# A four-layer graph stack on eight cores: test steps and weight conversions moved between stages

### Which function is being tuned?

```python
def _L0_gnn_ref(x, Coefficient2, A):            # called with (x, adj, adj); x is 2048 x 512
    adj = adjacent_mat((A + A.T) * 0.5)         # + identity, scaled by the degrees
    return (Coefficient2 @ adj) @ x
def _L2_gnn_ref(input, adj, ...):
    ...
    support = jax.nn.relu(jnp.matmul(x / act_delta, weight_q / wgt_delta) * act_delta * wgt_delta)
    support_q = _act_quant(support, act_alpha2, bit)
    output = jnp.matmul(adj / adj_scaling_factor, support_q / support_delta)
    return output * adj_scaling_factor * support_delta
def _L3_gnn_ref(sent_embed, adj_tensor, W_q, b_q, W_k, b_k, W_v, b_v):
    q, k, v = (sent_embed @ W.T + b for W, b in ...)
    spare_z = scale * (q @ k.T) * adj_tensor
    spare_z = jnp.where(spare_z == 0.0, -10000.0, spare_z)
    return jax.nn.relu(jax.nn.softmax(spare_z, axis=1) @ v)
x = _layernorm(x + _L0_gnn_ref(x, adj, adj))
x = _layernorm(x + _L1_gnn_ref(x, adj, ...))    # attention over listed pairs
x = _layernorm(x + _L2_gnn_ref(x, adj, ...))
x = _layernorm(x + _L3_gnn_ref(x, adj, ...))
```

### Which lines change?

- Test steps 0, 1 and 2 stand beside the first product, steps 3 to 11 in the first nine tiles of the second, one a tile, then 12 and 13, and 14 and 15, in a tile each.
- Rows 12 and 13, and 14 and 15, share a slot: two transfers fill one slot, and it is free when the second of them has been used.
- In the first product, `first_out(i)` and `symmetric` now come ahead of `v2_low(i)`, and `scaled` behind it; the low halves of tiles 8 and 9 come behind the sums of tiles 9 and 10.
- The high and low halves of `W_q` (`weight_high(1, .)`, `weight_low(1, .)`) are no longer made in the last tiles of the second product: ScalarE makes the high ones behind the first turned tile of the third, VectorE the low ones behind `bias_pair`.

```diff
--- before.py
+++ after.py
@@ -59,11 +59,10 @@
 
 T_BANKS, CI_BANK = (4, 5), 2
 
-CHECKS_FIRST = {10: 0, 11: 1, 13: 2, 14: 3}
-
-CHECKS_SECOND = [(n,) for n in range(4, 14)] + [(14, 15)]
-WEIGHTS_AT = (12, 12, 14, 14)
-WEIGHT_PARTS = ((0, 0), (0, 1), (1, 0), (1, 1))
+CHECK_UNITS = tuple((n,) for n in range(12)) + ((12, 13), (14, 15))
+
+CHECKS_FIRST = {10: 0, 11: 1, 13: 2}
+WEIGHTS_AT = 12
 VERDICT_AT = 4
 CHOICE_AT = 11
 Q_AT = 2
@@ -282,23 +281,31 @@
 
     def landed(n):
 
-        return 16 * sum(2 if i < T else 1 for i in range(n % SLOTS, n + 1, SLOTS))
+        return 16 * sum(2 if i < T else len(CHECK_UNITS[(i - T) // 2]) for i in range(n % SLOTS, n + 1, SLOTS))
 
     CHECK = T
-    LOADS = CHECK + 2 * T
+    LOADS = CHECK + 2 * len(CHECK_UNITS)
+    FIRST_UNITS = len(CHECKS_FIRST)
+    unit_of = {i: u for u, unit in enumerate(CHECK_UNITS) for i in unit}
+
+    def slot_part(i, plain):
+
+        u = unit_of[i]
+        at = i * P if i == CHECK_UNITS[u][0] else 0
+        return stage[(CHECK + 2 * u + plain) % SLOTS][:, at:at + N - i * P]
 
     def turned_slot(i):
-        return stage[(CHECK + 2 * i) % SLOTS][:, i * P:N]
+        return slot_part(i, 0)
 
     def plain_slot(i):
-        return stage[(CHECK + 2 * i + 1) % SLOTS][:, i * P:N]
+        return slot_part(i, 1)
 
     def slot_free(n):
 
         if n < T:
             return [("row_sum", n + 1), ("B_made", n + 1)]
-        i, plain = divmod(n - CHECK, 2)
-        return [("miss" if plain else "asym", i + 1)]
+        u, plain = divmod(n - CHECK, 2)
+        return [("miss" if plain else "asym", CHECK_UNITS[u][-1] + 1)]
 
     SECOND, THIRD = HT, HT + T
 
@@ -358,11 +365,12 @@
                     sp.dma_start(x[:, n, :], a["x"][n * P:(n + 1) * P, :]).then_inc(arrived, 16)
                 else:
 
-                    i, plain = divmod(n - CHECK, 2)
-                    if plain:
-                        sp.dma_start(plain_slot(i), a["adj"][i * P:(i + 1) * P, i * P:N]).then_inc(arrived, 16)
-                    else:
-                        sp.dma_start(turned_slot(i), a["adjT"][i * P:(i + 1) * P, i * P:N]).then_inc(arrived, 16)
+                    u, plain = divmod(n - CHECK, 2)
+                    for i in CHECK_UNITS[u]:
+                        if plain:
+                            sp.dma_start(plain_slot(i), a["adj"][i * P:(i + 1) * P, i * P:N]).then_inc(arrived, 16)
+                        else:
+                            sp.dma_start(turned_slot(i), a["adjT"][i * P:(i + 1) * P, i * P:N]).then_inc(arrived, 16)
                 if n == 1:
                     sp.dma_start(mem.scal[:], a["scalars"]).then_inc(S("scalars_in"), 16)
                 if n == SLOTS:
@@ -574,14 +582,14 @@
                     qT_out(m - 2)
                 if m >= 2:
                     support(m - 2)
-                if 0 < m <= len(CHECKS_SECOND):
-                    for n in CHECKS_SECOND[m - 1]:
-                        squared(n)
+                if m and FIRST_UNITS + m <= len(CHECK_UNITS):
+                    for i in CHECK_UNITS[FIRST_UNITS + m - 1]:
+                        squared(i)
                 if m >= 2:
                     v3_high(m - 2)
-                for part, at in zip(WEIGHT_PARTS, WEIGHTS_AT):
-                    if m == at:
-                        weight_high(*part)
+                if m == WEIGHTS_AT:
+                    weight_high(0, 0)
+                    weight_high(0, 1)
             qT_out(T - 2)
             support(T - 2)
             x2_store(T - 1)
@@ -616,6 +624,8 @@
 
             for n in range(ROUNDS):
                 turned(OWN, n)
+            weight_high(1, 0)
+            weight_high(1, 1)
 
             def numerators(n):
                 i, c = UNITS[n]
@@ -783,7 +793,7 @@
 
             def symmetric(i):
 
-                for n in (CHECK + 2 * i, CHECK + 2 * i + 1):
+                for n in (CHECK + 2 * unit_of[i], CHECK + 2 * unit_of[i] + 1):
                     dve.wait_ge(S(f"rows_in{n % SLOTS}"), landed(n))
                 dve.scalar_tensor_tensor(turned_slot(i), turned_slot(i), 1.0, plain_slot(i), ALU.mult, ALU.not_equal,
                                          accum_out=asym[:, i:i + 1]).then_inc(S("asym"), 1)
@@ -819,13 +829,18 @@
             weight_mean()
             for i in range(HT, T):
                 first_out(i)
+                if i == HT + 1:
+                    v2_low(HT)
+                if i == HT + 2:
+                    v2_low(HT + 1)
+                    weight_deviation()
                 if i == HT + 4:
                     weight_steps()
-                v2_low(i)
-                if i == HT + 2:
-                    weight_deviation()
                 if i in CHECKS_FIRST:
                     symmetric(CHECKS_FIRST[i])
+                if i >= HT + 2:
+                    v2_low(i)
+                if i in CHECKS_FIRST:
                     scaled(CHECKS_FIRST[i])
 
             def moments(buf, made, n):
@@ -960,7 +975,7 @@
 
             for m in range(T):
                 summed_up(m)
-                checks = CHECKS_SECOND[m] if m < len(CHECKS_SECOND) else ()
+                checks = CHECK_UNITS[FIRST_UNITS + m] if FIRST_UNITS + m < len(CHECK_UNITS) else ()
                 for n in checks:
                     symmetric(n)
                 if m >= 2:
@@ -981,9 +996,9 @@
                     slot_scales()
                 if m == CHOICE_AT + BATCHES + 2:
                     d_row_out()
-                for part, at in zip(WEIGHT_PARTS, WEIGHTS_AT):
-                    if m == at + 1:
-                        weight_low(*part)
+                if m == WEIGHTS_AT + 1:
+                    weight_low(0, 0)
+                    weight_low(0, 1)
             support(T - 2)
             v3_low(T - 2)
             compared(OWN)
@@ -1110,6 +1125,8 @@
                     for t in range(OWN + 1):
                         own_rows(t)
                     bias_pair()
+                    weight_low(1, 0)
+                    weight_low(1, 1)
                 if OWN <= m < CT - 1:
                     own_rows(m + 1)
                 compared(m + 3)
```

### What did one profiled run look like?

The page is one execution under the profiler, slowest core; times in us unless marked ns, Lnnn a source line. Parts: engine busy times, 40 slices in busy tenths (PEclk is TensorE's granted clock), DMA queues, the critical chain, the costliest instruction groups (busy, mean ns, idle before and its releaser), DMA issues.

```text
span 388.7 us, 5365 instructions; the slowest of 8 cores (381.2 to 388.7 us)
## 1 busy us (share of the span) xinstructions
PE 356.8 (92%) x2022; PEld 174.0 (45%) x2022; DVE 272.6 (70%) x540; ACT 169.5 (44%) x226; POOL 64.9 (17%) x139
## 2 busy tenths in 40 slices
PE   2689899999999979899999989998998999999894
PEld 1234344444444434344444435553445665555441
DVE  0777574589777667799886666895757573776874
ACT  1665675632143462465653342424234143355440
POOL 5222223300000001111211111112033322101001
PEclk9899999999999999999999999999999999999998
DMA  7999999980035558666444114003645533100001
GB/s 205 317 306 273 334 320 324 335 285 2 0 112 180 175 155 185 169 187 189 131 116 129 55 43 135 29 29 135 187 141 185 195 137 135 29 1 2 0 2 55
DMA packets 16204, 57.53 MB, mean 148 GB/s; under 512 B 2201, under 2 KB 2993, under 8 KB 12978
## 3 DMA queue, kind: packets, MB, share of 16 engines
q1 hardware_dynamic: 12530, 45.12, 38.3%
q0 software_dynamic: 1344, 7.87, 6.0%
q10 hardware_dynamic: 2304, 4.20, 2.8%
HBM read 52.45 MB, written 4.73 MB: 147 GB/s over the span
## 4 chain that ended last, share of the span: by engine, by line
PE 36%; DVE 18%; DMA 10%; ACT 6%; issue 4%; POOL 3%; SPq 0%; DVEq 0%; POOLq 0%; ACTq 0%
PE psum L1266 16%; PE psum L1366 9%; DMA arena<-in_adj 6%; PE psum L1299 3%; DMA arena<-in_adjT,arena 2%; DMA arena<-in_W_qT 2%; DVE arena L795 2%; ACT arena L526 2%; DVE arena L788 2%; ACT arena L524 1%; PE psum L1426 1%; PE psum L1551 1%; PE psum L1479 1%; PE psum L1450 1%; ACT big L517 1%
## 5 line engine op out<-in xcount | busy, mean ns | idle before, releaser
L1266 PE MATMUL psum<-big 128*128 128x512 f16 x744 | 165.6, 379 | 2.2 <-DVE big L735 2.2
L1266 PEld LDWEIGHTS psum<-big 128*128 128x128 f16 x744 | 71.8, 98 | 85.6 <-DVE big L735 2.7
L1366 PE MATMUL psum<-big 128*128 128x512 f16 x256 | 58.7, 379 | 0.4 <-DVE arena L1014 0.4
L1247 PE MATMUL psum<-big 128*128 128x512 f16 x224 | 52.6, 388 | 6.7 <-DVE big L710 6.6
L1247 PEld LDWEIGHTS psum<-big 128*128 128x128 f16 x224 | 21.3, 100 | 36.8 <-DVE big L710 12.5
L1366 PEld LDWEIGHTS psum<-big 128*128 128x128 f16 x256 | 24.2, 98 | 26.7 <-DVE arena L1014 0.9
L506 ACT ACTIVATE big<-arena 128x2048 f32<-128x2048 f32 x16 | 30.4, 1902 | 10.0 <-DMA arena<-in_x 10.0
L553 ACT ACTIVATE arena<-psum,small 128x512 f32<-128x512 f32 x16 | 11.0, 687 | 44.1 <-PE psum L1299 40.7
L517 ACT ACTIVATE big<-arena,small 128x512 f16<-128x512 f32 x16 | 11.4, 720 | 41.2 <-DVE arena L730 32.9
L788 DVE SCALAR_TENSOR_TENSOR arena<-arena 128x2048 f32<-128x2048 f32 (+15 forms) x16 | 20.6, 1287 | 11.6 <-DMA arena<-in_adj 11.6
L710 DVE SCALAR_TENSOR_TENSOR big<-arena,small,big 128x512 f16<-128x512 f32 x16 | 12.0, 751 | 22.1 <-ACT big L511 22.1
(11 more groups left out here) (230 smaller groups left out, 443.6 us busy)
## 6 DMA issues: line engine op xcount, KB each, us to landing
arena<-in_adj SPq DMA_DIRECT2D x17, 1024.0 KB, 7.7
arena<-in_x SPq DMA_DIRECT2D x16, 256.0 KB, 9.1
x_scratch<-arena ACTq DMA_DIRECT2D x16, 256.0 KB, 3.8
arena<-row_scratch SPq DMA_DIRECT2D x1, 1024.0 KB, 12.6
arena<-in_adjT SPq DMA_DIRECT2D x1, 1024.0 KB, 11.9
big<-in_L_w SPq DMA_DIRECT2D x1, 1024.0 KB, 13.1
arena<-in_W_k SPq DMA_DIRECT2D x1, 1024.0 KB, 6.8
arena<-in_W_qT SPq DMA_DIRECT2D x1, 1024.0 KB, 6.7
```

The source lines that it names most:

```text
L1247: last = pe.matmul(psum[:, j, :], B[:, k, j * P:(j + 1) * P], v1[:, k, h, :], start=(k == 0 and h == 0), stop=(k == T - 1 and h == 1), ski ...
L1266: last = pe.matmul(psum[:, bank(s), :], B[:, k, i * P:(i + 1) * P], v[:, k, h, :], start=(k == first and h == 0), stop=(k == T - 1 and h = ...
L1366: last = pe.matmul(psum[:, bank(THIRD + t), :], b_turned(t, k), v3[:, k, h, :], start=(k == 0 and h == 0), stop=(k == T - 1 and h == 1), s ...
```

### How long did it take before?

| | |
|---|---|
| time before, median of 3 runs | 392.35 us (391.1 to 394.22) |
| the profiled execution | 391.58 us, span of the slowest core 388.7 us |
| spans of cores 0 to 7 | 384.8, 387.2, 386.7, 388.7, 381.7, 385.0, 381.2, 388.4 us |
| busy: TensorE, VectorE, ScalarE, GpSimd | 356.8 (92%), 272.6 (70%), 169.5 (44%), 64.9 us (17%) |
| TensorE busy from 139.5 to 170 us (30.5 us), core 3 / core 7 / core 6 | 26.26 / 29.00 / 30.50 us |
| TensorE busy from 170 to 224 us (54 us), all cores | 54.00 us |
| TensorE busy from 224 to 257 us (33 us), core 3 | 31.09 us |
| TensorE busy from 257 to 287 us (30 us), core 3 | 28.66 us |
| TensorE busy from 287 to 313 us (26 us), core 3 | 23.64 us |
| VectorE busy from 170 to 200 us (30 us), core 3 | 26.52 us |

### What was predicted before the run?

TensorE was taken to bound the kernel from mid first product to the last tile. Terms: 2.2 + 0.9 + 1.9 + 1.3 - 2.3 = 4.0 us less on the profiled core, about 3.6 on the slowest: 388.8 us, range 385.5 to 392.0.

### What happened to the run time?

New time over old: 0.9872, so faster.

The changed kernel takes 387.95 us (median of 5 runs, 386.72 to 388.85), the kernel before 392.92 us in the same comparison: ratio 0.9872, 95% interval 0.9834 to 0.9910, that is 4.97 us less. The profiled execution of the changed kernel took 388.01 us, with a span of 385.0 us on its slowest core, now core 6. Core 3, from which the rows of before were read, fell from 388.7 to 381.0 us.

What follows compares the result with a forecast made beforehand.

Steps and rivals of the forecast that it cites:

- four places of core 3: TensorE's waits: last low half 2.24 us, late rows 1.82, GpSimd 1.91, ScalarE's conversion of the last weights 1.33.
- Three steps instead of four: Beside the first product: TensorE's 2.24 us wait for the last low half should go, counted as 2.2 us.
- Half of the 1.8 us: Start of second product: row 3 is loaded early but following steps are longer, so 0.9 us of TensorE's wait goes.
- The other side that the prediction named: Second product: each following test step is one row longer, so its transfers take longer; only about half of 1.8 us counted.
- The shared slots end the wait for GpSimd: Second product: paired last rows land before they are tested, removing TensorE's wait for GpSimd, about 1.9 us.
- The moved conversion costs 2.3 us and saves 1.3: ScalarE's conversion moves to idle time, saving 1.3 us; VectorE's subtractions delay the product of the queries by about 2.3 us.
- The strongest way to the other side: Second product held up as before, front gains nothing, moved subtractions cost 2.3 us: 394.7 us; chance 0.09 slower by over 1%.

### Why was the prediction right, and where its reasons were not?

The main cause: TensorE bounds the kernel behind the loading phase, and the change takes away waits of TensorE at the start of the second product and inside it. Two of its four parts do that. One puts the low halves (VectorE's part of a product's right side, made once ScalarE's high half is there) behind the next piece of VectorE's work, here called the order. The other lets the last two test rows share a slot. The table shows TensorE's waits from the second half of the first product to the end, in us, as the mean of the eight cores in the one traced execution of each kernel:

| TensorE waits | before | slot alone | order alone | order and slot | whole change |
|---|---|---|---|---|---|
| at the start of the second product | 1.4 | 1.4 | 0.1 | 0 | 0 |
| behind late rows, before the first support products (those of the quantised layer) | 0.6 | 1.0 | 0 | 0.1 | 0.6 |
| for GpSimd, before the sum of the neighbours | 1.9 | 0 | 1.9 | 0 | 0 |
| for the second mean of the weights | 0.6 | 0.6 | 0 | 0 | 0 |
| behind the conversion of `W_q`, before a support product | 0.7 | 0.8 | 0.7 | 0.5 | 0 |
| before the product with `W_k` | 0.7 | 0.5 | 0.7 | 0.7 | 0 |
| before the product of the queries | 0 | 0 | 0 | 0 | 2.0 |
| all waits, smaller places included | 9.3 | 7.8 | 6.9 | 4.8 | 6.1 |
| cores that fell to half clock | 3 | 1 | 6 | 0 | 4 |
| the way from the second half of the first product to the end | 304.84 | 302.54 | 302.35 | 298.71 | 300.68 |

A straight line fitted to this way, core by core over all eight traced kernels, gives 292.8 us + 1.2 times the waits of the core + 0.9 times what the lower clock took from it (the sum of stretch times one minus granted clock). It misses a core by 0.25 us (root mean square), so waits and clock are the account of the differences. With the order and the slot the kernel took 384.0 us (ratio to the kernel before 0.9821, interval 0.9736 to 0.9906), with the whole change 387.95 us (0.9872, 0.9834 to 0.9910). These intervals overlap, but the mean span of the cores over all timed executions says the same: 386.9 us before (7 executions), 379.5 with the two parts (4), 381.6 with the whole change (5). The other parts, three test steps beside the first product with rows 12 and 13 in one slot, and the late conversion of `W_q`, gave back 1.97 us.

- **Where the time would come from.** The prediction summed TensorE's waits at four places of core 3, then the slowest, and set the moved conversion against them: 4.0 us for core 3, 3.6 us for the slowest core, 388.8 us. It measured 387.95 us. All four waits fell on core 3, to nothing: 2.24, 1.82, 1.91 and 1.33 us. But the span of core 3 fell by 7.7 us, nearly twice the 4.0; the total fits because another core is now the slowest. Core 6, before the quickest with 381.2 us, rose to 385.0 with a late row and half clock of its own. That the slowest core met the forecast is in part luck.
- **Three steps instead of four end the wait at the start of the second product: sufficient, but not needed.** The prediction named no other cause. With the new order of the low halves but four steps, seven of eight cores had no such wait, and the eighth 0.6 us. With three steps but the old order, none had it. The prediction overlooked that VectorE stood idle for 8.8 us before the low halves, waiting for ScalarE's high half, while other work stood behind it in the order of the program; the new order alone cut this to 2.9 us, while VectorE's waits for late rows there rose from 1.9 to 4.4 on core 3. The Trainium skill ("TensorE: Matmul & The Clock Gate", Architectural detail) says that the queues of ScalarE and VectorE are strictly first in, first out; by that rule such an idle stretch can be filled only by moving the work ahead of the wait, and the 8.8 and 2.9 us agree. With the old order the three steps would have paid, by an estimate about 2.3 us: the slot alone took 302.54 us, the late conversion costs 1.15 (if it costs the same there), and with all but the new order the way took 301.35. With the new order there was nothing left for them to gain at the start.
- **Half of the 1.8 us behind the late rows: more on core 3, nothing in the mean of the cores.** Core 3 lost all of it, and its VectorE no longer waited 3.58 us in the first tile, since row 3 had its data. In the mean of the cores the waits behind late rows stayed at 0.6 us; they had been on four cores, core 3 most, and were now on six, core 6 most with 2.14 us. The other side that the prediction named, steps that are one row longer, is what shows here: with the order alone, and four steps, no core had such a wait. Putting step 3 back beside the first product (and rows 12 and 13 into slots of their own) took 0.48 us off the mean core, and 0.82 us with the old place of `W_q`, and left 0.1 us of these waits each time.
- **The shared slots end the wait for GpSimd.** Right: 1.91 us before, none after, and none with the shared slot alone. The term was too small all the same. Before, cores 1, 2 and 7 fell to half clock behind this wait (granted clock 0.83 from 230 to 240 us), which the rows of core 3 did not show.
- **The moved conversion costs 2.3 us and saves 1.3.** The cost came as foreseen in kind: 1.98 us before the product of the queries on all eight cores. The saving behind the conversion was 1.33 us on core 3 and only 0.7 in the mean. Two things that the sum did not have came on top. The wait of 0.2 to 1.7 us before the product with `W_k`, which six of eight cores had before, disappeared. Against that, the 1.98 us were followed by half clock on cores 2, 4 and 7, where the product of the queries took 7.07 us instead of 5.40. With the conversion put back alone the mean core was 1.15 us quicker and no core had the slow stretch: 386.03 us (ratio 0.9794, interval 0.9715 to 0.9874). The net of the two terms, a loss of 1.0 us, was thus about right.
- **What the sum left out.** A wait of 0.6 us for the second mean of the weights, on every core, went with the new order and stayed with the old one. And a wait seems to cost more than its line says: the fit above gives 1.2 us for each us, and before the sum of the neighbours the weight loads stood still for 2.40 us and the matmuls for 1.91. Why is not shown.

The strongest way to the other side, a second product held up as before by VectorE and longer rows, came on one core only, core 6 with its 2.14 us. From 224 to 257 us, where the wait for GpSimd had been, TensorE was busy without a gap on all cores (33.00 of 33 us, 31.1 before).

The total was right partly because errors of opposite sign met: the order of the low halves, the `W_k` wait and the half clock behind the wait for GpSimd were worth more than nothing, the third step less than assumed, and the half clock behind the new wait was not foreseen. In the traces the two good parts together bring 1.3 us more than the sum of both alone. By the fit about 0.8 us of it is the clock: 3 cores fell to half clock before, 1 with the slot alone, 6 with the order alone and none with both. It need not hold for other executions: over all that were timed, the mean span fell by 4.1 us with the slot alone (4 executions), by 4.1 with the order alone (1), and by 7.4 with both (4), less than the sum.

### What carries over to other kernels?

Look for idle time of an engine ahead of a result that another engine is making, with other work waiting behind it: reordering that one engine was worth 2.5 us here, before any work was moved off it. Read a wait on all cores before it goes into a sum: the 1.8 us behind late rows on the slowest core were 0.6 us in the mean, and after the change they stood on another core, which became the slowest. A change of several parts should be taken apart even when it wins; here two parts together ran at 384.0 us, and all four at 387.95, with a mean core 1.97 us quicker. Work moved out of a place with slack must be checked where it lands: 2.35 us of VectorE work right ahead of the matmul that needs it became a wait of 2.0 us of TensorE on every core.

### What did the runs show of the hardware?

A wait of TensorE of about 2 us may bring it down to the lower of its two clocks, 1.2 instead of 2.4 GHz, on some cores and not on others. The changed kernel on core 2, around its wait before the product of the queries (stretch: us, busy, granted clock, DMA share, GB/s):

```profile
280.00:286.00 6.00, 4.50 (x44) 1.00 0.61 218
286.00:288.00 2.00, 0.25 (x5) 1.00 0.53 78
288.00:290.00 2.00, 1.77 (x13) 0.78 1.02 375
290.00:292.00 2.00, 2.00 (x11) 0.50 0.37 101
292.00:294.00 2.00, 2.00 (x18) 0.86 0.85 233
```

The granted clock is 1.00 through the wait and falls when the work is back, to 0.50, which costs 7.07 - 5.40 = 1.67 us. It hit 3 of 8 cores behind the 1.9 us wait before the change, 6 of 8 behind the same wait with the new order of the low halves alone, and 3 of 8 behind the 1.98 us wait after the change (3 of 8 also with test step 3 put back beside the first product, 1 of 8 with the old order of the low halves put back). Core 6 after the change was hit behind its 2.14 us, while core 3 before it was not behind its 2.24. With the two good parts alone, where no wait behind the loading phase is longer than 1.3 us, the clock stayed up on all cores from 80 to 360 us, and so it did with `W_q` put back, though one core there waited 2.1 us. Why one core is hit and the next is not, these runs do not show. The Trainium skill ("TensorE: Matmul & The Clock Gate", Part 1: The HAM clock gate) lists a state of 1.2 GHz for an idle TensorE and one of 2.4 GHz for a busy one; the granted clock of 0.50 and 1.00 agrees.
